# First attention of a fused two-layer kernel: VectorE reads the scores of group 0 after the first stack of the next batch, and not after the second

## The chip, the cores and the metric

One Trainium2 chip, of which the program uses one core. The metric is device time in microseconds (us) of one execution. The core has five engines that take their instructions in order and wait for each other by semaphores: TensorE (PE, with its weight loads PEld), VectorE (DVE), ScalarE (ACT), GpSimd (POOL) and SyncE (SP), which here issues DMA transfers.

## The reference

Two layers over x of shape (8, 256, 128), each an attention against a context and a mixture of experts. The change is in the first attention, which is causal, has 16 heads of 8 and adds relative scores:

```python
q = (jnp.einsum('bsd,ed->bse', query, Wq) + bq).reshape(B, S, H, dh).transpose(0, 2, 1, 3)
k = (jnp.einsum('bsd,ed->bse', key, Wk) + bk).reshape(B, S, H, dh).transpose(0, 2, 1, 3)
QEr = jnp.einsum('bhsd,ld->bhsl', q, Er_s)
Srel = _skew(QEr)
QK = jnp.einsum('bhsd,bhtd->bhst', q, k)
attn = (QK + Srel) / math.sqrt(dh)
attn = jnp.where(causal[None, None], attn, -jnp.inf)
attn = jax.nn.softmax(attn, axis=-1)
out = jnp.einsum('bhst,bhtd->bhsd', attn, v)
```

The result is added to x, and the first experts, the second attention and the second experts follow.

## The kernel before

The first attention loops over 8 batches (b = 0 to 7), and in each over 4 groups of 4 heads (g = 0 to 3). Each engine has an order of its own, written out by hand, and in it the work for batch b lies between pieces of the work for batch b+1. These pieces matter here:

- **Chunks.** TensorE's `chunk(b+1, p, c)` (L609) projects two groups into one of the two banks of `ring`: c = 0 and 1 are queries, 2 and 3 are keys. ScalarE's `chunk` (L465) writes their rounded part to `high` (L472), and VectorE's `stack(b+1, p, c)` (L321, instructions at L331) reads the bank and `high` and writes `a_qst` (c = 0, 1) or `a_kst` (c = 2, 3). This says "stack 0" to "stack 3" for them. Each adds one to `stack_ready`.
- **The ring.** TensorE's `fill(b, n)` (L587) hands out a bank when what lay in it two fills earlier was read. For chunk 2 that is stack 0, for chunk 3 it is stack 1; for the first relative product it is stack 2, and for the second it is stack 3.
- **Scores.** TensorE's `scores(b, p, g, fills)` (L639, matmuls at L647) makes three fills per group, f = 0, 1, 2, in the two banks of `scb`; f = 2 takes the bank of f = 0, so it waits until VectorE has read f = 0 (`t_ready`). VectorE's `scores(b, p, g)` (L336, L348) adds the relative scores and takes the maximum of each row: four short instructions for f = 0, two longer ones each for f = 1 and f = 2.
- **After the scores.** GpSimd subtracts the maximum (`less_max`, L273), TensorE transposes (L656), ScalarE takes the exponential (L505), TensorE weights the values (L672).
- **Relative scores.** TensorE's `relative` (L636) for batch b+1, copied out by ScalarE (L497, `a_qe`), written to DRAM by SP (L195) and read back skewed (L212, `a_tr`). ScalarE's copy of group 2 waits for the write of group 0 from the same buffer.
- **Lending.** At (b, n) in `LENT`, TensorE lends the bank of fill n to the routing of the first experts before the fill itself (`lend`, L596). One of them is (7, 4), the bank of chunk 3 of batch 7, in the pass b = 6.

At the turn from one batch to the next the orders are these. TensorE: chunk 0 of b+1 (issued in the pass before), weighting, chunk 1, scores f = 0 and 1 of group 0, eight transposes, chunk 2, scores f = 2, four transposes, chunk 3, weighting, scores f = 0 and 1 of group 1, relative products of b+1. VectorE: stack 0, stack 1, scores of group 0 (three fills), stack 2, stack 3, scores of group 1.

Of the kernel before, what the change touches and what calls it, by code (L numbers as in the profile page):

```python
# [30 lines left out]
def after(eng, sem, count):  # L31

    if not (isinstance(count, int) and count <= 0):
        eng.wait_ge(sem, count)
# [43 lines left out]
def relative_attention(nc, X, ident, bank, x_dram, d, rel, ahead):  # L78
# [4 lines left out]
    with ExitStack() as ctx:  # L83
# [3 lines left out]
        def sem(name):  # L87
            return ctx.enter_context(nc.semaphore("a0_" + name))
# [52 lines left out]
        stack_ready = sem("stack_ready")  # L141
# [9 lines left out]
        XT, CHUNK, RELATIVE, VALUES, FILLS = 0, 1, 5, 5 + 3 * G, 6 + 3 * G  # L151

        def bank_of(fill):
            return ring[fill % 2]
# [144 lines left out]
        def _(dve):  # L299
            def statistics(b, p):  # L300
                dve.wait_ge(x_in[min(b, 1)], 16 if b else 32)
                after(dve, rstd_ready, b - 1)
                for t in range(IT):
                    ins = nc.vector.bn_stats(stats[:, p, t, :], tokens(X, b, t))
                ins.then_inc(bn_raw, 1)
                dve.wait_ge(bn_raw, b + 1)
                for t in range(IT):
                    ins = nc.vector.bn_aggr(mv[:, p, t, :], stats[:, p, t, :])
                ins.then_inc(bn_mean, 1)
                dve.wait_ge(bn_mean, b + 1)  # L310
                nc.vector.tensor_scalar(veps[:, p, :], mv[:, p, :, 1], EPS, None, ALU.add).then_inc(var_ready, 1)

            def normalize(b, p):
                dve.wait_ge(rstd_ready, b + 1)
                after(dve, ring_full, FILLS * (b - 2) + XT + 1)
                for t in range(IT):
                    ins = nc.vector.tensor_scalar(xn[:, p, t, :], tokens(X, b, t), mv[:, p, t, 0:1],
                                                  rstd[:, p, t:t + 1], ALU.subtract, ALU.mult)
                ins.then_inc(xn_ready, 1)

            def stack(b, p, c):  # L321

                dve.wait_ge(ring_read, FILLS * b + CHUNK + c + 1)
                to = (qst[:, p] if c < 2 else kst[:])[:, 2 * (c % 2):2 * (c % 2) + 2, :]
                if c < 2:
                    after(dve, sc_full, 12 * (b - 1))
                else:
                    after(dve, kmask_in, 64 * b)
                for j in range(2):
                    g = 2 * (c % 2) + j  # L330
                    ins = nc.vector.scalar_tensor_tensor(  # L331
                        to[:, j, :], bank_of(CHUNK + c)[:, j * S:j * S + S], (bqR if c < 2 else bkR)[:, g:g + 1],
                        high[:, c % 2, j, :].bitcast(F32), ALU.add, ALU.subtract)
                ins.then_inc(stack_ready, 1)

            def scores(b, p, g):  # L336

                u = 4 * b + g
                after(dve, tm_ready, 2 * (u - 1))
                dve.wait_ge(tr_in[g], 16 * IT * (b + 1))  # L340
                for f in range(3):
                    dve.wait_ge(sc_full, 3 * u + f + 1)
                    src = scb[(g + f) % 2]
                    for k in range(HH if f == 0 else 2):
                        hh = k if f == 0 else 2 * (f - 1) + k
                        n = P if f == 0 else S
                        c = slice(0, P) if f == 0 else slice(P, P + S)
                        ins = nc.vector.tensor_tensor_reduce(  # L348
                            out=T[:, g % 2, hh, c], in0=src[:, k * n:k * n + n], in1=tr[:, g, hh, c],
                            scale=1.0, scalar=LOWEST, op0=ALU.add, op1=ALU.max,  # L350
                            accum_out=rowmax[:, g % 2, min(f, 1), hh:hh + 1])
                    ins.then_inc(t_ready, 1)

            def less_max(b, g):
                u = 4 * b + g
                dve.wait_ge(tm_ready, 2 * u)
                after(dve, tt_full, 3 * (u - 1))
                for t in range(IT):
                    c = slice(0, P) if t == 0 else slice(P, P + S)
                    dve.wait_ge(t_ready, 3 * u + 1 + 2 * t)  # L360
                    nc.vector.tensor_tensor(
                        Tm[:, g % 2, :, c], T[:, g % 2, :, c],
                        rowmax[:, g % 2, t, :].unsqueeze(2).to_broadcast([P, HH, P * (t + 1)]),
                        ALU.subtract).then_inc(tm_ready, 1)

            def output(b, p):

                after(dve, x_new, b)
                for t in range(IT):
                    dve.wait_ge(o_full, IT * b + t + 1)  # L370
                    o = outp[t][:].rearrange("p (h e) -> p h e", e=QUAD)
                    nc.vector.reciprocal(rden[:, t, :], o[:, :, DH]).then_inc(rden_ready, 1)
                    dve.wait_ge(rden_ready, IT * b + t + 1)
                    nc.vector.tensor_tensor(att[:, t, :].rearrange("p (h e) -> p h e", e=DH), o[:, :, 0:DH],
                                            rden[:, t, :].unsqueeze(2).to_broadcast([P, H, DH]),
                                            ALU.mult).then_inc(att_ready, 1)
                dve.wait_ge(att_ready, IT * b + IT)
                dve.wait_ge(x_biased, b + 1)
                nc.vector.tensor_tensor(tokens(X, b, 0, IT), tokens(X, b, 0, IT),
                                        att[:].rearrange("p t d -> p (t d)"), ALU.add).then_inc(x_new, 1)  # L380
# [22 lines left out]
            def routing(b, g):  # L403

                if (b, g) in FINAL:
                    dve.wait_ge(x_new, FINAL[b, g])
                for _ in range(SHARED.get((b, g), 0)):
                    next(ahead["vector"])

            for b in range(B):  # L410
                p = b % 2
                begun, more, further = b >= 1, b + 1 < B, b + 2 < B
                if more:
                    stack(b + 1, 1 - p, 0)
                    stack(b + 1, 1 - p, 1)
                scores(b, p, 0)
                if more:
                    stack(b + 1, 1 - p, 2)
                    stack(b + 1, 1 - p, 3)
                routing(b, 0)  # L420
                scores(b, p, 1)
                if further:
                    statistics(b + 2, p)
                if not more:
                    less_max(b, 1)
                routing(b, 1)
                scores(b, p, 2)
                if not more:
                    less_max(b, 2)
                if begun:  # L430
                    output(b - 1, 1 - p)
                if further:
                    normalize(b + 2, p)
                routing(b, 2)
                scores(b, p, 3)
                if not more:
                    less_max(b, 3)
                routing(b, 3)
# [145 lines left out]
        def _(pe):  # L584
# [11 lines left out]
            def lend(b, n):  # L596

                if (b, n) in LENT:
                    pe.wait_ge(ring_read, FILLS * b + n - 1)
                    next(ahead["tensor"])  # L600

            def xT(b, p):
# [95 lines left out]
            for b in range(B):  # L698
                p = b % 2
                begun, more, further = b >= 1, b + 1 < B, b + 2 < B  # L700
                n = b + 1, 1 - p
# [6 lines left out]
                if more:  # L708
                    lend(b + 1, 4)
# [18 lines left out]
                if (b + 1, 10) in LENT:  # L728
                    scores(b, p, 2, two)
                    lend(b + 1, 10)  # L730
                    transposed(b, 1, two)
                    relative(*n, 1, third)
                    relative(*n, 2, two)
                else:
                    if more:
                        relative(*n, 1, third)
                    scores(b, p, 2, two)
                    if more:
                        relative(*n, 2, two)
                    transposed(b, 1, two)  # L740
# [10 lines left out]
                if more:  # L751
                    lend(b + 1, 14)
# [2009 lines left out]
```

## Time and profile before

| | before |
|---|---|
| runs | 614.49, 616.99, 618.14 us; median 616.99 |
| profiled execution | 615.65 us, span 613.8 us |
| TensorE busy | 536.6 us (87%) |
| VectorE busy | 421.7 us (69%) |
| ScalarE busy | 385.4 us (63%) |
| GpSimd busy | 263.4 us (43%) |
| first attention, stack 0 of batch 1 to batch 7 | from 31.69 to 187.13 us of the span |

The profiled execution took 1.85 us more than its span. A row of the timeline gives the start, the busy time, the engine, the line and what was written and read; a bracket at its end gives the idle time before it on its engine and what ended that. Rows marked x2, x4 or x8 are merged instructions. The seven turns in the first attention (stack 0 of batches 1 to 7) begin at 31.69, 55.28, 83.15, 107.16, 134.36, 159.93 and 187.13 us, and from the second on stack 1 follows stack 0 by 1.85 us and stack 2 follows stack 1 by 3.07 us in each.

### The profile page before, as it was taken

Reading aid. Unit: us, or ns where it says so; the run is one execution under the profiler, and the core shown is the slowest. Engines: PE = TensorE matmul, PEld = TensorE weight load, DVE = VectorE, ACT = ScalarE, POOL = GpSimd, SP = SyncE. Lnnn points to the kernel's source line nnn. Section 1 sums busy time; section 2 is a strip of 40 time slices with the busy share of each in tenths; the row PEclk is TensorE's granted clock in tenths of the full one; section 3 lists DMA queues with packets and bytes.
Section 4 is the critical chain, followed back from the end, with each engine's and each line's share of the span. In section 5 each row is a group of like instructions: output and inputs, shape, how many; then the busy total and the mean of one; then the engine's idle time right before and its main releaser. Section 6 shows DMA issues by size and latency. Waiting matters only on the chain. (4 is left out here: it accounts for less than half of the span.)

```text
span 613.8 us, 11815 instructions
## 1 busy us (share of the span) xinstructions
PE 536.6 (87%) x3456; PEld 373.3 (61%) x3456; DVE 421.7 (69%) x1474; ACT 385.4 (63%) x828; POOL 263.4 (43%) x249
## 2 busy tenths in 40 slices
PE   4788789888887876897996999999999888999997
PEld 2456566566655654675885566666666556676764
DVE  3286567758766777662864888888888675878864
ACT  2567577776776643663684778678778754455443
POOL 6245446636553883474624503220021403554543
PEclk9689899999999899997998999999999998999999
DMA  9899999898977795564423210120410101000000
GB/s 276 235 332 314 264 305 274 277 301 261 302 220 243 217 333 184 128 175 120 119 52 77 74 38 24 45 61 1 131 35 9 28 1 40 1 18 0 20 18 17
DMA packets 106990, 85.46 MB, mean 139 GB/s; under 512 B 7440, under 2 KB 102672, under 8 KB 106800
## 3 DMA queue, kind: packets, MB, share of 16 engines
q1 hardware_dynamic: 97456, 76.89, 42.8%
q0 software_dynamic: 2192, 4.72, 2.6%
q10 hardware_dynamic: 7280, 3.09, 1.8%
q8 instruction: 30, 0.49, 0.3%
q14 instruction: 32, 0.26, 0.1%
HBM read 39.86 MB, written 36.44 MB: 124 GB/s over the span
## 5 line engine op out<-in xcount | busy, mean ns | idle before, releaser
L273 POOL TENSOR_TENSOR a_Tm<-a_T,a_rowmax 128x512 f32<-128x512 f32 (+1 forms) x58 | 85.0, 1468 | 92.8 <-DVE a_rowmax L348 90.1
L1614 DVE TENSOR_REDUCE a_nmax<-bank 128x2 f32<-128x512 f32 x128 | 87.1, 695 | 21.4 <-PE bank L1839 13.7
L1736 ACT ACTIVATE a_PT<-bank 128x512 f32<-128x512 f32 x128 | 73.9, 608 | 36.9 <-PE bank L1856 36.8
L348 DVE CUSTOM_DVE_ANT_0 a_T<-bank,a_tr 128x128 f32<-128x128 f32 (+1 forms) x256 | 75.4, 353 | 16.9 <-PE bank L647 13.9
L497 ACT COPY a_qe<-bank 128x512 f32<-128x512 f32 x96 | 54.8, 596 | 33.1 <-PE bank L636 29.0
L2520 PE MATMUL bank<-m_s_xparts,m_s_parts 128*128 128x512 f32 x216 | 67.7, 450 | 0.9 <-PEq L2005 0.9
L505 ACT ACTIVATE a_PT<-bank 128x512 f32<-128x512 f32 x96 | 54.7, 608 | 15.2 <-PE bank L656 14.4
L1856 PE MATMUL bank<-a_qm,a_kmask 128*128 128x256 f32 x256 | 62.4, 326 | 1.7 <-DVE a_qm L1623 1.1
L2202 POOL TENSOR_TENSOR m_s_hid<-m_s_scaled,m_s_bcS 128x512 f32<-128x512 f32 x32 | 41.1, 1289 | 49.3 <-DVE m_s_scaled L2340 43.2
L656 PE MATMUL bank<-identity,a_Tm 128*128 128x128 f32 x384 | 53.8, 276 | 6.6 <-ACT a_PT L505 4.4
L1856 PEld LDWEIGHTS bank<-a_qm,a_kmask 128*128 128x128 f32 x256 | 41.9, 189 | 26.7 <-issue 17.2
L1839 PE MATMUL bank<-a_kmask,a_qst 128*128 128x512 f32 x128 | 54.7, 429 | 2.3 <-PEq L1393 1.1
L656 PEld LDWEIGHTS bank<-identity,a_Tm 128*128 128x128 f32 x384 | 44.5, 141 | 15.8 <-issue 5.1
L2520 PEld LDWEIGHTS bank<-m_s_xparts,m_s_parts 128*128 128x128 f32 x216 | 41.0, 194 | 19.1 <-issue 12.1
L636 PE MATMUL bank<-a_ErM,a_qst 128*128 128x512 f32 x96 | 43.1, 473 | 10.3 <-ACT a_qe L497 5.6
L647 PE MATMUL bank<-a_kmask,a_qst 128*128 128x512 f32 x96 | 39.9, 470 | 10.8 <-DVE a_rowmax L348 9.5
L1873 PE MATMUL bank<-a_PT,a_vaug 128*32 128x256 f32 x512 | 40.3, 391 | 1.4 <-ACT a_PT L1736 1.4
L2419 ACT ACTIVATE m_s_tanh<-bank 128x512 f32<-128x512 f32 x36 | 21.5, 598 | 31.5 <-PE bank L2520 30.6
L1005 POOL DMA_INDIRECT m_slots<-m_s_xn,m_s_index x32 | 32.8, 1024 | 17.0 <-issue 8.6
L331 DVE SCALAR_TENSOR_TENSOR a_qst<-bank,a_bqR,a_high 128x256 fp32r<-128x256 f32 x32 | 14.0, 480 | 36.9 <-ACT a_high L472 36.9
L916 POOL DMA_INDIRECT m_s_xn<-m_slots_out,m_s_index x32 | 31.4, 981 | 15.9 <-issue 8.7
L2329 DVE SCALAR_TENSOR_TENSOR m_s_gated<-m_s_tanh,bank 128x512 f32<-128x512 f32 x36 | 24.6, 684 | 18.4 <-ACT m_s_tanh L2419 18.3
(215 smaller groups left out, 1143.8 us busy)
## 6 DMA issues: line engine op xcount, KB each, us to landing
relative_scores<-a_qe SPq DMA_DIRECT2D x32, 512.0 KB, 5.4
a_tr<-relative_scores SPq DMA_DIRECT2D x32, 512.0 KB, 6.2
relative_scores<-a_qe SPq DMA_DIRECT2D x32, 256.0 KB, 4.8
a_tr<-relative_scores SPq DMA_DIRECT2D x32, 256.0 KB, 4.4
a_kmask<-a_kst SPq DMA_DIRECT2D x64, 128.0 KB, 4.3
m_s_xt<-m_slots SPq DMA_DIRECT2D x22, 128.0 KB, 2.2
m_slots_out<-m_s_ys ACTq DMA_DIRECT2D x22, 128.0 KB, 1.8
m_slots<-m_s_zeros SPq DMA_DIRECT2D x6, 384.0 KB, 7.6
```

The costliest lines, as they stand in the source:

```text
L273: nc.gpsimd.tensor_tensor(Tm[:, g % 2, :, c], T[:, g % 2, :, c], rowmax[:, g % 2, t, :].unsqueeze(2).to_broadcast([P, HH, P * (t + 1)]), A ...
L348: ins = nc.vector.tensor_tensor_reduce(out=T[:, g % 2, hh, c], in0=src[:, k * n:k * n + n], in1=tr[:, g, hh, c], scale=1.0, scalar=LOWEST, ...
L497: nc.scalar.copy(to, src).then_inc(ring_read, 1)
L505: nc.scalar.activation(to, ttb[(g + f) % 2][:].rearrange("p (h i) -> p h i", i=P), ACT.Exp, scale=SCALE).then_inc(pt_ready, 1)
L636: nc.tensor.matmul(to[:], qst[:, p, g, t * P:t * P + P], er, start=True, stop=True).then_inc(ring_full, 1)
L656: ins = nc.tensor.transpose(ttb[(g + f) % 2][:, hh * P:hh * P + P], Tm[:, g % 2, hh, f * P:f * P + P], ident[:])
L1614: nc.vector.tensor_reduce(nmax[:, g % 2, f // 2, c:c + QUAD + 1:QUAD], score_bank(u, f)[:].rearrange("p (h j) -> p h j", j=S), AX.X, ALU.m ...
L1736: nc.scalar.activation(PT[:, g % 2, f].rearrange("p j i -> p (j i)"), stb[f % 2][:], ACT.Exp, scale=SCALE).then_inc(pt_ready, 1)
L1839: nc.tensor.matmul(score_bank(G * b + g, f)[:], qst[:, p, g, t * P:t * P + P], kmask[p][:, 2 * k:2 * k + 2, g, :], start=True, stop=True). ...
L1856: ins = nc.tensor.matmul(stb[f % 2][:, jt * S:jt * S + S], kmask[p][:, f, g, jt * P:jt * P + P], qm[:, g % 2, :], start=True, stop=True)
L2202: nc.gpsimd.tensor_tensor(hid[:, n % (LAG + 1), :], scaled[:, m % 2, :], bcS[:, m % 2, :], ALU.mult).then_inc(hid_weighed, 1)
L2520: ins = nc.tensor.matmul(to, parts[:, which, wp, i, :], x[:, xp, :], start=(n == 0), stop=(n == 2))
```

## The change

VectorE's order at the turn changes: `scores(b, p, 0)` now comes between stack 0 and stack 1. TensorE's order stays. Since the lent bank (7, 4) is the one from which stack 1 reads, and stack 1 is later now, `lend` has one more wait, which is for stack 1 in that one place.

```diff
@@ VectorE, the loop over batches
                 if more:
                     stack(b + 1, 1 - p, 0)
-                    stack(b + 1, 1 - p, 1)
                 scores(b, p, 0)
                 if more:
+                    stack(b + 1, 1 - p, 1)
                     stack(b + 1, 1 - p, 2)
                     stack(b + 1, 1 - p, 3)
                 routing(b, 0)
@@ TensorE, lend
                 if (b, n) in LENT:
                     pe.wait_ge(ring_read, FILLS * b + n - 1)
+                    if 0 <= n - 2 - CHUNK < 4:
+                        pe.wait_ge(stack_ready, 4 * b + n - 2 - CHUNK + 1)
                     next(ahead["tensor"])
```

VectorE's program at the first turn, before: the two query stacks (`a_qst`, two instructions each), then the first reads of the scores.

```order
26 L331 SCALAR_TENSOR_TENSOR a_qst<-bank,a_bqR,a_high 128x256 [waits a0_ring_read]
27 L331 SCALAR_TENSOR_TENSOR a_qst<-bank,a_bqR,a_high 128x256
28 L331 SCALAR_TENSOR_TENSOR a_qst<-bank,a_bqR,a_high 128x256 [waits a0_ring_read]
29 L331 SCALAR_TENSOR_TENSOR a_qst<-bank,a_bqR,a_high 128x256
30 L348 ISA a_T,a_rowmax<-bank,a_tr 128x128 [waits a0_sc_full,a0_tr_in0]
```

VectorE at the same place with the change, from the last fill of the scores (`a_T`, 128x256) on.

```order
40 L348 ISA a_T,a_rowmax<-bank,a_tr 128x256 [waits a0_sc_full]
41 L348 ISA a_rowmax 128x1
42 L348 ISA a_T,a_rowmax<-bank,a_tr 128x256
43 L348 ISA a_rowmax 128x1
44 L331 SCALAR_TENSOR_TENSOR a_qst<-bank,a_bqR,a_high 128x256 [waits a0_ring_read]
45 L331 SCALAR_TENSOR_TENSOR a_qst<-bank,a_bqR,a_high 128x256
46 L331 SCALAR_TENSOR_TENSOR a_kst<-bank,a_bkR,a_high 128x256 [waits a0_kmask_in,a0_ring_read]
```

The second pair of `a_qst` (stack 1) has moved from ahead of the scores to behind all three fills of them, and stands directly ahead of the keys' stacks (`a_kst`).

TensorE at the same turn, the same rows in both kernels: scores f = 0 and 1, chunk 2, scores f = 2, chunk 3 and scores of group 1 (the eight and four transposes lie between them from the second turn on).

```order
28 L647 MATMUL bank<-a_kmask,a_qst 128x512 [waits a0_kmask_in]
29 L647 MATMUL bank<-a_kmask,a_qst 128x512
30 L620 MATMUL bank<-a_ctxT,a_WkR 128x256 [waits a0_ctx_in1,a0_stack_ready,a0_ring_read]
31 L620 MATMUL bank<-a_ctxT,a_WkR 128x256
32 L647 MATMUL bank<-a_kmask,a_qst 128x512 [waits a0_t_ready,a0_kmask_in]
33 L620 MATMUL bank<-a_ctxT,a_WkR 128x256 [waits a0_stack_ready,a0_ring_read]
34 L620 MATMUL bank<-a_ctxT,a_WkR 128x256
```

Nothing moved on TensorE, but its row 33 (chunk 3) waits for stack 1, which VectorE now reaches only after reading what row 32 writes.

## Rows read from the trace of the kernel before

**Rows 1.** The page's part 1: busy us (share of the span) xinstructions.

```profile
PE 536.6 (87%) x3456; PEld 373.3 (61%) x3456; DVE 421.7 (69%) x1474; ACT 385.4 (63%) x828; POOL 263.4 (43%) x249
```

**Rows 2.** Windows of two batches: stretch, us, busy by engine, PEclk, DMA share, GB/s.

```profile
55.28:83.15 27.87, 23.08 (x168) 16.61 (x167) 16.66 (x84) 18.24 (x36) 13.14 (x10) 0.94 0.99 294
83.15:107.16 24.01, 21.58 (x168) 15.19 (x167) 17.84 (x94) 18.05 (x36) 13.08 (x10) 1.00 0.95 282
```

**Rows 3.** Timeline, VectorE, the turn at 107 us (pass b = 3).

```profile
107.16 0.88 DVE L331 SCALAR_TENSOR_TENSOR a_qst<-bank,a_bqR,a_high 128x256 fp32r<-128x256 f32 x2 [2.21 <-ACT a_high L472]
109.01 0.88 DVE L331 SCALAR_TENSOR_TENSOR a_qst<-bank,a_bqR,a_high 128x256 fp32r<-128x256 f32 x2 [0.97 <-ACT a_high L472]
109.80 0.28 DVE L348 CUSTOM_DVE_ANT_0 a_T<-bank,a_tr 128x128 f32<-128x128 f32 x1
...
111.39 0.42 DVE L348 CUSTOM_DVE_ANT_0 a_T<-bank,a_tr 128x256 f32<-128x256 f32 x1
...
112.08 0.87 DVE L331 SCALAR_TENSOR_TENSOR a_kst<-bank,a_bkR,a_high 128x256 fp32r<-128x256 f32 x2
...
113.74 0.88 DVE L331 SCALAR_TENSOR_TENSOR a_kst<-bank,a_bkR,a_high 128x256 fp32r<-128x256 f32 x2 [0.79 <-ACT a_high L472]
```

**Rows 4.** Timeline, TensorE and ScalarE, the same turn.

```profile
107.56 0.82 PE L647 MATMUL bank<-a_kmask,a_qst 128*128 128x512 f32 x2
...
109.09 1.03 PE L620 MATMUL bank<-a_ctxT,a_WkR 128*128 128x256 f32 x4
...
110.87 0.48 PE L647 MATMUL bank<-a_kmask,a_qst 128*128 128x512 f32 x1 [0.75 <-DVE a_rowmax L348]
...
111.62 1.03 PE L620 MATMUL bank<-a_ctxT,a_WkR 128*128 128x256 f32 x4
...
112.69 1.02 ACT L472 ACTIVATE a_high<-bank,a_bkL,a_low 128x256 fp32r<-128x256 f32 x2 [0.21 <-PE bank L620]
...
114.76 0.47 PE L636 MATMUL bank<-a_ErM,a_qst 128*128 128x512 f32 x1 [0.43 <-DVE a_kst L331]
```

**Rows 5.** Timeline, TensorE, the first turn (stack 0 at 31.69 us).

```profile
32.96 1.83 PE L620 MATMUL bank<-a_ctxT,a_WkR 128*128 128x256 f32 x4
...
35.57 1.02 PE L620 MATMUL bank<-a_ctxT,a_WkR 128*128 128x256 f32 x4
```

**Rows 6.** Timeline, TensorE, the turn at 187 us, where a bank is lent.

```profile
191.15 0.20 PE L1283 MATMUL bank<-m_s_chosen,m_s_before 128*128 128x72 f32 x1
...
193.77 1.10 PE L620 MATMUL bank<-a_ctxT,a_WkR 128*128 128x256 f32 x4 [1.04 <-ACT m_s_rank L1184]
```

**Rows 7.** Timeline, ScalarE and SP: relative scores copied, written, and waited for.

```profile
40.66 0.61 ACT L497 COPY a_qe<-bank 128x512 f32<-128x512 f32 x1
...
45.84 0.96 SPq L212 DMA_DIRECT2D a_tr<-relative_scores  x2
...
64.85 0.59 ACT L497 COPY a_qe<-bank 128x512 f32<-128x512 f32 x1
...
70.23 0.58 ACT L497 COPY a_qe<-bank 128x512 f32<-128x512 f32 x1 [1.90 <-DMA relative_scores<-a_qe]
...
71.48 0.91 SPq L212 DMA_DIRECT2D a_tr<-relative_scores  x2
...
92.72 0.59 ACT L497 COPY a_qe<-bank 128x512 f32<-128x512 f32 x1
...
96.84 1.27 SPq L212 DMA_DIRECT2D a_tr<-relative_scores  x2
```

**Rows 8.** Timeline, TensorE, the first scores of the last batch.

```profile
214.86 0.74 PE L647 MATMUL bank<-a_kmask,a_qst 128*128 128x512 f32 x2 [1.13 <-DMA a_kmask<-a_kst]
```

**Rows 9.** Windows of 2 us, columns as in rows 2.

```profile
72.00:74.00 2.00, 1.27 (x6) 1.30 (x7) 0.00 (x0) 1.64 (x5) 0.29 (x1) 0.53 0.77 180
74.00:76.00 2.00, 2.00 (x12) 1.64 (x11) 0.96 (x4) 0.51 (x1) 0.00 (x0) 0.61 1.05 307
110.00:112.00 2.00, 1.25 (x8) 1.06 (x8) 2.00 (x15) 1.47 (x4) 1.04 (x1) 1.00 1.09 364
```

## Prediction

> **What bounds the kernel now.** I read the page first. TensorE is busy 87% of the span, VectorE 69%, ScalarE 63% [rows 1], so no engine is full, and what an edit is worth hangs on the waits of its place. The change touches the first attention alone, so I next took windows from one stack 0 to the next. A batch takes 24 to 28 us, in which TensorE is busy 21.58 of 24.01 us in one and 23.08 of 27.87 in another, with the DMA engines at 0.95 and 0.99 of their time [rows 2]. The reader should see two candidates for the bound: a loop through TensorE and its helpers, and the DMA.
>
> Then the timeline of one turn, 107 to 115 us, walked backwards. The second relative product starts at 114.76, released by stack 3, after 0.43 us of idle TensorE [rows 4]. Stack 3 starts at 113.74, after VectorE idled 0.79 us for ScalarE's `high` [rows 3]. That `high` starts at 112.69, released by chunk 3, and chunk 3 starts at 111.62 behind scores f = 2 and four transposes [rows 4]. Scores f = 2 starts at 110.87, after 0.75 us of idle TensorE, because VectorE reads f = 0 only from 109.80, behind stack 1 [rows 3, 4]. So the turn is one chain: stack 1, read f = 0, scores f = 2, chunk 3, `high`, stack 3, relative product. From there I followed the chain to the next stack 0 in this batch: relative copies and exponentials on ScalarE and products and transposes on TensorE alternate. I found no idle time there that both engines share, so a later stack 3 makes a later next turn, unless a DMA landing was the later of two things waited for.
>
> **The change, part by part.** Nothing is added or removed but one wait; the cost lies in the order. I work the same turn out anew, from stack 0 at 107.16.
>
> *What comes earlier.* The two score matmuls start at 107.56 and take 0.82 us [rows 4]. The last read of the group started 0.52 us after its matmul (110.87 to 111.39) [rows 3, 4], so f = 0 is readable at about 108.1, and stack 0 ends at 107.16 + 0.88 = 108.04. The read of f = 0 starts at about 108.2 where it was 109.80: 1.6 us earlier. The 0.75 us for which TensorE waited is then gone, and scores f = 2 runs right after chunk 2, at 109.09 + 1.03 = 110.12 where it was 110.87 [rows 4].
>
> *What comes later.* f = 2 can be read from 110.12 + 0.52 = 110.64. Until then VectorE, which takes its instructions in order, has read f = 1 and stands still, and stack 1, whose inputs have been ready since 109.01 [rows 3], stands behind that wait. The read of f = 2 takes 112.08 - 111.39 = 0.69 us [rows 3]. Stack 1 runs from 111.33 to 112.21 (0.88). Stack 2 follows at about 112.12, where it was 112.08: no matter. But chunk 3 needs the bank that stack 1 reads. It started at 111.62; its weights can now load from about 112.3, so its matmuls start at about 112.4, 0.8 us later. The third matmul of the scores, 0.75 us earlier, only moves TensorE's idle time from ahead of it to ahead of chunk 3. `high`, released by chunk 3 with just 0.21 us of idle time before [rows 4], moves with it, and so do stack 3, the relative product and VectorE's scores of group 1, which stand behind stack 3. Queued behind chunk 3 on TensorE are weighting, the scores of group 1 and the first relative product, all 0.8 us later. GpSimd gets group 0 about 1.6 us earlier, but the transposes that take its result stand behind the second relative product in TensorE's order, so that gives nothing.
>
> *The seven turns.* The distances of stack 0, 1, 2 are the same in six of them, so the 0.8 holds for the turns at 83, 107, 134 and 160 us: 4 x 0.8 = 3.2.
>
> At 187 us the lent bank makes it more. The routing matmuls start at 191.15 [rows 6], behind scores f = 2 alone. They now wait for stack 1, which ends 5.05 us after stack 0 (112.21 - 107.16), at 187.13 + 5.05 = 192.18: about 1.1 later, and the ranks they make release chunk 3 at 193.77 [rows 6]. Term: 1.1.
>
> At 31.69 us chunk 2 ends at 32.96 + 1.83 = 34.79 [rows 5]. So scores f = 2 starts there, is read from 35.31, stack 1 runs 36.0 to 36.9, and chunk 3 starts at about 37.0 instead of 35.57 [rows 5]: 1.4 later. Behind this turn the chain meets a landing. The write that follows the copy at 40.66 lands by 45.84, when SP issues the read that waits for it, 4.57 us after the copy's end; the shortest such stretch is 96.84 - 93.31 = 3.53 [rows 7]. If the write has backlog ahead of it, the landing moves by only 1.4 - 1.04 = 0.36; if none, by 1.4. I take 0.9.
>
> At 55.28 us the 0.8 meets more slack: ScalarE idled 1.90 us for a landing at 70.23, and the second write landed by 71.48, 6.04 us after the copy that began at 64.85 ended [rows 7], 2.5 us over the shortest. With the DMA engines at 0.99 [rows 2], I think it waits in their queues and lands when it did. Bounds 0 and 0.8; I take 0.2, near the first, since 2.5 is three times the delay.
>
> After 207 us the last batch waits for DMA again, 1.13 us for the masked keys at 214.86 [rows 8]. Its issue moves with the chain, yet the transfers may have backlog of their own. Bounds: nothing given back, or the whole 1.1 of the lent turn; I take 0.4 back, nearer to nothing.
>
> *Sum.* 3.2 + 1.1 + 0.9 + 0.2 - 0.4 = 5.0 us. Against the profiled execution's own 615.65 that is 620.65. That execution lies 1.34 below the median of the runs, 616.99, against which it is 622.0. I say 621.5. With every bound low: 3.2 + 1.1 + 0.36 + 0 - 1.1 = 3.6; high: 3.2 + 1.1 + 1.4 + 0.8 = 6.5.
>
> **The clock.** TensorE ran at 0.53 and 0.61 of full speed, 1.2 GHz for most of it, in 72 to 76 us, after it had idled through most of 70 to 72; in 110 to 112 us, where it was busy 1.25 of 2 us, the grant stayed 1.00, the 2.4 GHz level [rows 9]. In the new order the hole ahead of chunk 3 is about 1.3 us long (four transposes end near 111.0) and the 0.75 us hole before it closes, so I expect 1.00 there. The Trainium skill, "TensorE: Matmul & The Clock Gate" (Part 1), says an idle array falls back to half rate until activity releases it. By that rule alone each turn would be suspect; the 110 to 112 row speaks against it for holes of this size.
>
> **The rivals.**
>
> *The DMA paces it all.* The engines are at 0.95 even in the batch without a large wait [rows 2]. If write and read-back backlogs absorb the shift everywhere as at 55 us, only the lent turn or nothing is left: 616 to 618. For it: the shares. Against: at 96.84 the write landed 3.53 us after its copy, with no backlog to hide in, and in the batch after 107 us I found no DMA wait. 0.22.
>
> *Not slower: the slow-clock stretch at 72 to 76 us goes away.* With landings fixed at 70.23 and 71.48 and TensorE's work ahead of them 0.8 us later, its idle stretch is 0.8 us shorter, and may leave the clock up. Worth 2 x (1 - 0.53) + 2 x (1 - 0.61) = 1.7 us [rows 9]. It decides only if the shifts are absorbed too: 615.65 - 1.7 = 613.9. Alone it turns 5.0 into 3.3. 0.08 for the whole.
>
> *The hole brings the clock down at each turn.* Some 1.7 us more at each of seven, 12 us: near 633. 0.04, since the row at 110 us denies it. This is what the page named above would do.
>
> *The change does what its order says:* stack 1 held behind f = 2, chunk 3 held behind stack 1, and the loop carries it on. 0.66, own range 618.7 to 625.
>
> **How the numbers follow.** Half a per cent, 3.1 us, is about what a measurement of this kernel can tell from no change. The forecast's sum is below that bound in about one case of ten, with the clock gain or more absorption. Slower: 0.6 of the 0.66, the 0.04, and a little of the absorbed case: 0.65. Faster: 0.06, from the not-slower rival with luck in the other slow stretches. Same: 0.29. The range reaches down to the absorbed case, 616.5, and up to 626, past the high sum, for waits I did not see in six turns.
>
> **What would show it.** In the changed profile: the second pair of `a_qst` 4.1 to 4.2 us after the first in each turn, where it was 1.85; the wait of `a_T` for the score matmul up by about 0.8 in each; TensorE's wait for `a_rowmax` at scores f = 2 gone, and a new wait of chunk 3 (L620) for `a_qst`, 1 us or more in each turn; stack 3 at 7.4 us after stack 0 instead of 6.58; GpSimd's first subtraction 1.6 us earlier. The batches from 83 to 187 us grow by 0.8 each, the one from 55 to 83 by less. I am wrong if those periods stay although stack 3 is later (then slack that I did not find), or if chunk 3 is not later.

## The result, and the profile after

| | before | after |
|---|---|---|
| median of the runs | 616.92 us (8 runs, 614.49 to 618.4) | 620.76 us (8 runs, 620.03 to 626.06) |
| ratio to before, 95% interval | | 1.0075, 1.0047 to 1.0103 |
| profiled execution, span | 615.65, 613.8 us | 621.01, 619.2 us |
| stack 0 of batch 7 | 187.13 us | 188.53 us |
| last update of `X` in the first attention (L379) | 241.63 us | 244.12 us |

The change makes the kernel slower. The medians are 3.8 us apart; the ratio, which compares runs side by side, says 4.6 us (2.9 to 6.4). In the changed kernel the lines from L598 on are two higher (L620 is L622, L647 is L649, L656 is L658). The page's part 1 of after shows as little as it did before [rows 1]:

```profile
PE 540.4 (87%) x3456; PEld 375.4 (61%) x3456; DVE 422.4 (68%) x1474; ACT 384.8 (62%) x828; POOL 263.0 (42%) x249
```

The timeline of VectorE in after, at the turn that answers to [rows 3]; stack 0 starts at 106.85:

```profile
106.85 0.88 DVE L331 SCALAR_TENSOR_TENSOR a_qst<-bank,a_bqR,a_high 128x256 fp32r<-128x256 f32 x2 [2.20 <-ACT a_high L472]
108.02 0.29 DVE L348 CUSTOM_DVE_ANT_0 a_T<-bank,a_tr 128x128 f32<-128x128 f32 x1 [0.29 <-PE bank L649]
...
110.09 0.42 DVE L348 CUSTOM_DVE_ANT_0 a_T<-bank,a_tr 128x256 f32<-128x256 f32 x1 [0.45 <-PE bank L649]
...
110.79 0.87 DVE L331 SCALAR_TENSOR_TENSOR a_qst<-bank,a_bqR,a_high 128x256 fp32r<-128x256 f32 x2
111.58 0.86 DVE L331 SCALAR_TENSOR_TENSOR a_kst<-bank,a_bkR,a_high 128x256 fp32r<-128x256 f32 x2
114.00 0.88 DVE L331 SCALAR_TENSOR_TENSOR a_kst<-bank,a_bkR,a_high 128x256 fp32r<-128x256 f32 x2 [1.55 <-ACT a_high L472]
```

Read the times as distances from stack 0. The read of f = 0 comes after 1.17 us, where it was 2.64. Then VectorE stands 0.45 us for the third scores matmul, with stack 1 ready behind that wait; stack 1 starts after 3.94 us (was 1.85) and stack 3 after 7.15 (was 6.58). TensorE and ScalarE in the same turn of after, which answer to [rows 4]:

```profile
108.79 1.03 PE L622 MATMUL bank<-a_ctxT,a_WkR 128*128 128x256 f32 x4
109.47 0.59 PE L649 MATMUL bank<-a_kmask,a_qst 128*128 128x512 f32 x1
109.89 0.60 PE L658 MATMUL bank<-identity,a_Tm 128*128 128x128 f32 x4
111.80 1.10 PE L622 MATMUL bank<-a_ctxT,a_WkR 128*128 128x256 f32 x4 [1.31 <-DVE a_qst L331]
...
112.94 1.02 ACT L472 ACTIVATE a_high<-bank,a_bkL,a_low 128x256 fp32r<-128x256 f32 x2 [1.42 <-PE bank L622]
```

L622 is the chunks, L649 the scores, L658 the transposes. The hole ahead of the third scores matmul (0.75 us) is gone, and one of 1.31 us stands ahead of chunk 3, which now starts 4.95 us after stack 0 and not 4.46. ScalarE's `high` for it starts 6.09 after it, not 5.53. The batches answer to [rows 2]; these are the windows of after from one stack 0 to the next:

```profile
55.61:82.23 26.62, 21.75 (x168) 15.32 (x167) 16.52 (x85) 18.03 (x36) 13.14 (x10) 1.00 0.97 294
82.23:106.85 24.62, 21.59 (x168) 15.27 (x167) 17.88 (x95) 17.94 (x36) 13.07 (x10) 1.00 0.99 296
```

The second is 0.61 us longer than before, with nearly the same busy times. The next three are 0.57, 0.56 and 0.58 us longer: 27.77, 26.13 and 27.78 us from one stack 0 to the next, where the starts given ahead of the prediction make 27.20, 25.57 and 27.20. The first is shorter by 1.25 us, at a granted clock of 1.00 where it was 0.94.

The lent turn in after (stack 0 at 188.53), TensorE, which answers to [rows 6]:

```profile
191.15 0.58 PE L649 MATMUL bank<-a_kmask,a_qst 128*128 128x512 f32 x1
193.43 0.27 PE L1285 MATMUL bank<-m_s_chosen,m_s_before 128*128 128x72 f32 x1 [1.70 <-ACT a_high L472]
...
196.12 2.05 PE L622 MATMUL bank<-a_ctxT,a_WkR 128*128 128x256 f32 x4 [1.04 <-ACT m_s_rank L1186]
198.10 1.51 PE L674 MATMUL bank<-a_PT,a_vaug 128*32 128x256 f32 x16
```

The routing matmul stands 4.90 us after stack 0 (was 4.02), chunk 3 7.59 (was 6.64). The bracket of the first names `high`; in the program the matmul stands behind the added wait for stack 1, which runs from 192.46 us, 3.93 after stack 0, and ends directly ahead of it. Then chunk 3 takes 2.05 us and not 1.10, and stack 3 comes 10.73 us after stack 0 and not 8.84. Windows of 2 us in after show why (the first decimal behind the busy times is the granted clock):

```profile
194.00:196.00 2.00, 1.08 (x10) 0.84 (x9) 0.12 (x1) 0.80 (x3) 0.52 (x1) 0.82 0.90 284
196.00:198.00 2.00, 1.88 (x4) 1.18 (x4) 0.00 (x0) 0.00 (x0) 0.00 (x0) 0.50 0.06 14
198.00:200.00 2.00, 2.00 (x18) 1.06 (x18) 0.74 (x2) 1.02 (x2) 0.00 (x0) 0.50 0.00 0
200.00:202.00 2.00, 2.00 (x7) 1.52 (x7) 1.76 (x10) 0.77 (x2) 0.00 (x0) 0.50 0.00 0
```

From 196 to 202 us TensorE was granted 0.50, the lower level of 1.2 GHz.

### The profile page after: what moved, and what is told of

Read it like the earlier page. It is cut to its first block and busy times, and to the rows that moved or that the text cites. A ratio compares the mean times of both kernels' runs of the same rounds, so it can differ in the third digit from the quotient of the medians.

```text
span 619.2 us, 11815 instructions
## 1 busy us (share of the span) xinstructions
PE 540.4 (87%) x3456; PEld 375.4 (61%) x3456; DVE 422.4 (68%) x1474; ACT 384.8 (62%) x828; POOL 263.0 (42%) x249
## 5 line engine op out<-in xcount | busy, mean ns | idle before, releaser
L658 PE MATMUL bank<-identity,a_Tm 128*128 128x128 f32 x384 | 53.8, 276 | 5.9 <-ACT a_PT L505 3.2
L658 PEld LDWEIGHTS bank<-identity,a_Tm 128*128 128x128 f32 x384 | 44.5, 141 | 16.1 <-issue 5.6
L649 PE MATMUL bank<-a_kmask,a_qst 128*128 128x512 f32 x96 | 40.5, 477 | 4.1 <-DVE a_rowmax L348 3.3
L1316 PE MATMUL bank<-m_s_W,m_s_xT 128*128 x92 | 38.0, 536 | 0.0
```

The source lines that it names most:

```text
L658: ins = nc.tensor.transpose(ttb[(g + f) % 2][:, hh * P:hh * P + P], Tm[:, g % 2, hh, f * P:f * P + P], ident[:])
```

## The experiments

Twelve kernels, each in five rounds beside the kernel before on the same chip. Theory A, which I start from: the price is the order at each turn, stack 1 behind f = 2 and chunk 3 behind stack 1. Theory B: scatter, or something outside the turns.

| | what differs from before | median us | ratio, 95% interval |
|---|---|---|---|
| e1 | the change again | 620.1 | 1.0053, 1.0026 to 1.0081 |
| e2 | stack 1 between f = 1 and f = 2 | 613.77 | 0.9956, 0.9930 to 0.9982 |
| e3 | stack 1 between f = 0 and f = 1 | 612.1 | 0.9932, 0.9905 to 0.9959 |
| e4 | the change in all passes but b = 6 | 618.14 | 1.0020, 0.9994 to 1.0047 |
| e5 | the change in b = 6 alone | 618.45 | 1.0041, 1.0017 to 1.0064 |
| e6 | the change in b = 1 alone | 617.38 | 1.0030, 1.0001 to 1.0059 |
| e7 | the change in b = 2 to 5 | 617.86 | 1.0035, 1.0016 to 1.0055 |
| e8 | the change, third scores matmul ahead of chunk 2 | 617.6 | 1.0020, 0.9994 to 1.0046 |
| e9 | the added wait alone | 616.35 | 0.9994, 0.9963 to 1.0025 |
| e10 | e5, third matmul ahead of chunk 2 in b = 6 | 616.31 | 1.0024, 0.9987 to 1.0061 |
| e11 | e3, third matmul ahead of chunk 2 | 613.78 | 0.9954, 0.9925 to 0.9984 |
| e12 | stacks and reads by turns | 612.8 | 0.9938, 0.9910 to 0.9965 |

The kernel before had medians of 616.13 (beside e1 to e4), 616.69 (e5 to e8) and 616.4 us (e9 to e12). In the kernels of the experiments the lines are up to a few higher again; the tiles named in a row say which piece it is.

**e1 to e4.** e1 is the changed kernel as it is. The diffs here and below are against it unless said otherwise, so every one of these kernels has the added wait. e2 and e3 put stack 1 at another place among the three reads; e3 is

```diff
                 if more:
                     stack(b + 1, 1 - p, 0)
-                scores(b, p, 0)
+                scores(b, p, 0, range(0, 1))
                 if more:
                     stack(b + 1, 1 - p, 1)
+                scores(b, p, 0, range(1, 3))
+                if more:
                     stack(b + 1, 1 - p, 2)
```

with a `fills` argument of VectorE's `scores`, and e2 has `range(0, 2)` and `range(2, 3)`. e4 keeps the old order where b is 6:

```diff
                     stack(b + 1, 1 - p, 0)
+                    if not (b != 6):
+                        stack(b + 1, 1 - p, 1)
                 scores(b, p, 0)
                 if more:
-                    stack(b + 1, 1 - p, 1)
+                    if b != 6:
+                        stack(b + 1, 1 - p, 1)
```

> The changed kernel once more, to see which parts of its profile repeat. Theory A (the turns are slower by their order) expects stack 0 to stack 3 at 7.1 us in the turns at 82, 107, 135 and 161 us again, the batch from 56 to 82 us near 26.6 with the clock at 1.00 in 72 to 76 us, stack 3 of the lent turn 10 to 11 us after stack 0, and a ratio of 1.005 to 1.010. Theory B (most of the loss arises behind the first attention by chance of the clock) expects the distance gained between 231 us and the end, 3 us in the first profile, to be different by 2 us or more here.

> The group's fills f = 0 and 1 are read, then stack 1, then f = 2. Theory A: what costs is that stack 1 stands behind the wait for scores f = 2. Here it starts about 2.7 us after stack 0, chunk 3 at about 3.75 (4.95 with the change, 4.46 before), stack 3 at about 5.95 (7.15 and 6.58). Four ordinary turns at 0.65 below before, the first and the lent one at 0.3 to 0.4, the one at 55 us absorbed by landings: 3.3 us faster than before, ratio 0.992 to 0.998. Theory B, the turns do not matter to the total: ratio 0.998 to 1.010 whatever chunk 3 does.

> Only f = 0 is read ahead of stack 1, then stack 1, f = 1, f = 2. Theory A: stack 1 starts about 2.0 us after stack 0, and chunk 3 is then limited by TensorE's own order at about 3.65, so stack 3 comes at 5.9, within 0.1 us of the kernel with f = 0 and 1 ahead; ratio to before 0.992 to 0.998, the same as that kernel within 0.002. If it is slower than that kernel by 0.3% or more, reading f = 1 early has a worth of its own that A does not have.

> The change at all turns but the one with the lent bank (pass b = 6), where the old order stays. Theory A: that turn took 1.9 us of the loss (stack 3 at 10.73 instead of 8.84 us after stack 0) and the slow clock behind it a part; without it the ratio is 1.000 to 1.005, and stack 3 comes 8.8 us after stack 0 there. Theory B: still 1.006 or more.

e1 shows the loss again, 3.3 us (1.6 to 5.0), with stack 3 at 7.13 us after stack 0 in the turn at 105 us and at 10.81 us in the lent one. B was right in one thing: the part behind the first attention did differ by more than 2 us between the two profiles (below), but e1's profiled execution, in which it was as short as before, still took 618.42 us against 615.65. The batch from 55 us took 25.58 us, and not near the 26.6 expected. e3 is the order of after with stack 1 taken from behind f = 2; VectorE in its turn at 104.38 us:

```profile
104.38 0.88 DVE L331 SCALAR_TENSOR_TENSOR a_qst<-bank,a_bqR,a_high 128x256 fp32r<-128x256 f32 x2 [2.20 <-ACT a_high L475]
105.54 0.29 DVE L349 CUSTOM_DVE_ANT_0 a_T<-bank,a_tr 128x128 f32<-128x128 f32 x1 [0.29 <-PE bank L652]
...
106.39 0.87 DVE L331 SCALAR_TENSOR_TENSOR a_qst<-bank,a_bqR,a_high 128x256 fp32r<-128x256 f32 x2
107.18 0.41 DVE L349 CUSTOM_DVE_ANT_0 a_T<-bank,a_tr 128x256 f32<-128x256 f32 x1
...
108.60 0.88 DVE L331 SCALAR_TENSOR_TENSOR a_kst<-bank,a_bkR,a_high 128x256 fp32r<-128x256 f32 x2
110.00 0.88 DVE L331 SCALAR_TENSOR_TENSOR a_kst<-bank,a_bkR,a_high 128x256 fp32r<-128x256 f32 x2 [0.52 <-ACT a_high L475]
```

Stack 1 starts 2.01 us after stack 0, nearly where it did before, the read of f = 0 keeps its early place, and on TensorE nothing is left of either hole:

```profile
106.98 0.58 PE L652 MATMUL bank<-a_kmask,a_qst 128*128 128x512 f32 x1
107.40 0.60 PE L661 MATMUL bank<-identity,a_Tm 128*128 128x128 f32 x4
107.84 1.03 PE L625 MATMUL bank<-a_ctxT,a_WkR 128*128 128x256 f32 x4
```

Chunk 3 starts at 3.46 us after stack 0 and stack 3 at 5.62, where 3.65 and 5.9 were expected. In e2 stack 3 stands at 5.91. This distance goes with the change of the last three ordinary batches, from one stack 0 to the next (before: 27.20, 25.57, 27.20); e8, e11 and e12 are described further down:

| | stack 3 after stack 0 | against before | change of the batches |
|---|---|---|---|
| e3 | 5.62 | -0.96 | -0.95, -0.95, -0.95 |
| e2 | 5.91 | -0.67 | (28.17, clock at 0.62 and 0.52 in 120 to 124 us), -0.67, -0.67 |
| e12 | 5.70 | -0.88 | (28.25, clock down to 0.50 in 120 to 126 us), -0.17, -0.59 |
| e11 | 6.07 | -0.51 | -0.51, -0.46, -0.50 |
| before | 6.58 | | |
| e8 | 6.66 | +0.08 | +0.11, +0.09, +0.12 |
| after | 7.15 | +0.57 | +0.57, +0.56, +0.58 |

In all of them but e12 what stack 3 gains or loses, these batches gain or lose. This is theory A, shown with both signs. The exception, e12, has the last read of group 0 behind stack 2, and in its batch from 132.60 us the third scores matmul of group 1 waits 1.21 us and stands 9.67 us after stack 0; in e3, in the batch from 130.63 us, it stands at 8.88:

```profile
142.27 0.50 PE L654 MATMUL bank<-a_kmask,a_qst 128*128 128x512 f32 x1 [1.21 <-DVE a_rowmax L349]
```

```profile
139.51 0.50 PE L652 MATMUL bank<-a_kmask,a_qst 128*128 128x512 f32 x1 [0.89 <-DVE a_rowmax L349]
```

That is 0.79 us, and e12's batch is 0.78 us longer than e3's. So the distance of stack 3 counts as long as nothing behind it becomes later. The batch before these, from 83 us, does not follow the distance so closely either: it grew by 0.61, 0.31, 0.69 and 0.29 us in after, e1, e4 and e7, with stack 3 at 7.13 or 7.14 us in all four. ScalarE's copy waits there for the landing of a write in after and e4 (0.23 and 0.30 us) and not in e1 and e7.

e4 left 1.2 us of the 3.3 that e1 lost (intervals -0.4 to 2.9 and 1.6 to 5.0), which points to the one lent turn, though the intervals overlap. e2 and e3 are not told apart by their times.

**e5 to e8.** e5, e6 and e7 are e4's diff with `b == 6`, `b == 1` and `2 <= b <= 5` in the place of `b != 6`. e8 has the changed order on VectorE and, on TensorE,

```diff
                 scores(b, p, 0, two)
                 if begun:
                     transposed(b - 1, 3, two)
-                if more:
-                    chunk(*n, 2)
                 scores(b, p, 0, third)
+                if more:
+                    chunk(*n, 2)
```

> Only the pass with b = 6 (the turn at 187 us) has the changed order; all others are as before. Theory A (order and clock at each turn): the stacks 0 come up to 187 us where they did before, stack 3 of that turn 10.7 us after stack 0 instead of 8.8, TensorE's clock falls from about 194 us instead of from 201, and what reaches the first X update is 1 to 2 us: time 617.2 to 618, ratio 1.002 to 1.003. Theory B (the price comes from elsewhere, or is scatter): ratio 1.000, first attention ends where it did.

> Only the pass with b = 1 (the turn at 55 us) has the changed order. Theory A: stack 3 comes 7.1 us after stack 0 in that turn instead of 6.6, but the granted clock at 72 to 76 us is 1.00 instead of 0.53 and 0.61, so that the period to the next stack 0 is 25.5 to 26.6 us instead of 27.9; later periods as before; ratio 0.996 to 0.998 (613.8 to 615). Rival C (the clock's fall at 72 us is set off by something else and not by this turn's order): the fall stays, the period is 28.4, ratio 1.001.

> Only the four passes b = 2 to 5, the ordinary turns, have the changed order. Theory A: each period after them is 0.57 us longer, 2.3 us in all, the turn at 55 us keeps its slow stretch and its 27.9 us, the lent turn its stack 3 at 8.8 us: ratio 1.0035 to 1.004, 618.3 to 618.6. If the ordinary turns had slack that takes the delay up, ratio 1.000; if each costs the 0.8 us first worked out, ratio 1.005.

> The changed order on VectorE in all passes, and TensorE issues the third scores matmul of group 0 ahead of chunk 2 of the relative scores. Theory A (what costs is that the third scores matmul waits behind chunk 2, so that VectorE writes the second stack later): the third matmul begins 2.1 us after stack 0 instead of 2.6, the second stack is written at 3.4 instead of 3.9, chunk 3 begins at 4.4 to 4.5 as before the change, stack 3 comes 6.6 us after stack 0, and the time goes back to 616.5 to 617.5, less what the clock gives at 72 to 76 us (615 to 617), ratio 0.998 to 1.001. Rival (chunk 2 behind it is late in its turn, and all that follows on TensorE with it): stack 3 stays at 7.1, ratio 1.005 to 1.007.

e7 came out as worked out: 2.2 us (1.0 to 3.4), with stack 3 at 7.13 and 7.14. The turn at 55 us did not keep the slow stretch in e7, as expected, but took 25.39 us. e5 cost 2.5 us (1.0 to 3.9), where 1 to 2 were expected; stack 3 of that turn stood at 10.73 us again. e6 missed: 1.9 us slower (0.1 to 3.6) where a gain was expected. The reason for expecting one fell with e5, in which the turn at 55 us has the old order. Its windows there:

```profile
72.00:74.00 2.00, 2.00 (x22) 1.55 (x24) 1.01 (x5) 1.11 (x3) 0.79 (x1) 1.00 0.97 282
74.00:76.00 2.00, 2.00 (x27) 1.58 (x20) 2.00 (x12) 0.99 (x3) 0.08 (x1) 1.00 1.13 301
```

The clock stays up there without the change, so that its fall in the trace of before came with one execution and not with the old order as such, and the batch after 55 us then takes 25.08 us, not 27.87. The old order at that turn had 25.08, 25.39, 24.87 and 25.90 us in e5, e7, e9 and e10 (mean 25.31), the changed one 26.62, 25.58, 25.49 and 25.10 in after, e1, e4 and e6 (mean 25.70). The 0.4 between them is less than their scatter.

In e8 the third matmul starts 1.84 us after the first two, 2.24 after stack 0, and chunk 2 follows it:

```profile
105.92 0.82 PE L649 MATMUL bank<-a_kmask,a_qst 128*128 128x512 f32 x2
106.58 1.03 PE L658 MATMUL bank<-identity,a_Tm 128*128 128x128 f32 x8
107.76 0.47 PE L649 MATMUL bank<-a_kmask,a_qst 128*128 128x512 f32 x1 [0.15 <-DVE a_rowmax L348]
108.07 1.03 PE L622 MATMUL bank<-a_ctxT,a_WkR 128*128 128x256 f32 x4
108.94 0.60 PE L658 MATMUL bank<-identity,a_Tm 128*128 128x128 f32 x4
109.98 1.10 PE L622 MATMUL bank<-a_ctxT,a_WkR 128*128 128x256 f32 x4 [0.45 <-DVE a_qst L331]
```

Chunk 3 stands 4.46 us after stack 0 (105.52), where it was before the change; stack 1 comes at 3.45, stack 3 at 6.66 and the batches from 83 us on are within 0.09 to 0.13 us of before. The hole is 0.45 and not 1.31 us. Its ratio, 1.0020, lies above the 0.998 to 1.001 expected; its time, 1.2 us over before (-0.4 to 2.8), is told apart neither from before nor from the changed kernel. That this order repairs the ordinary turns rests on the distances.

**e9 to e12.** e9 has the old order and the added wait. e10 is e5 with e8's order of TensorE in the pass b = 6 alone, e11 is e3 with it in all. e12 alternates on VectorE; against e3 it differs by

```diff
                 scores(b, p, 0, range(0, 1))
                 if more:
                     stack(b + 1, 1 - p, 1)
-                scores(b, p, 0, range(1, 3))
+                scores(b, p, 0, range(1, 2))
                 if more:
                     stack(b + 1, 1 - p, 2)
+                scores(b, p, 0, range(2, 3))
+                if more:
                     stack(b + 1, 1 - p, 3)
```

> Only the added wait of TensorE on the stacks of the borrowed bank is there; VectorE's order is that of before. Every stack it asks for has been read long before, so both theories expect no difference: ratio 0.998 to 1.002, stack 1 at 1.85 and stack 3 at 8.8 us in the turn at 187 us. If the wait itself cost the time, ratio 1.002 or more.

> The changed order in the turn at 187 us alone, with the third scores matmul of group 0 ahead of chunk 2 in that turn alone. In the run with the changed order in that turn alone stack 3 came 10.7 us after stack 0 and the ratio was 1.0041. Theory A (the time lost in this turn is the delay of stack 3 and of what lies behind it on TensorE): stack 3 at 9.3, ratio 1.000 to 1.002. Rival (any changed order in this turn costs the 2.5 us, by what it does to VectorE's other work there): ratio 1.003 to 1.005.

> VectorE reads the first third of group 0 alone between stack 0 and stack 1, as in the run whose ratio was 0.993, and TensorE issues the third scores matmul ahead of chunk 2. There the third matmul was behind chunk 2, and stack 3 came at 5.6 us. If the read of the third piece is still what VectorE waits for behind stack 1, stack 3 comes at 5.2 to 5.5 and ratio 0.989 to 0.992; if chunk 2 and stack 2 behind it are what counts, stack 2 comes later than 4.2 us and ratio 0.994 to 0.998.

> VectorE takes turns: stack 0, the first read of group 0, stack 1, the second read, stack 2, the third read, stack 3. If chunk 2 is ready in the bank by 3.0 us after stack 0, stack 2 goes at 3.2 instead of 4.2, the third read at 4.0, stack 3 at 5.0 to 5.3 instead of 5.6: ratio 0.989 to 0.993. If the maximum over the three reads, which the routing and all that follows wait for, counts more, its delay of 0.3 to 0.6 us gives the time back: ratio 0.993 to 0.996.

The wait alone costs nothing that is measured. e10's interval holds both expectations: not settled. Its twelve times lie in two groups, 614.66 to 616.32 and 619.27 to 622.78 us. Stack 3 came at 9.31 us, yet the last update of `X` came 55.56 us after stack 0, as late as in e5 (55.44); e8, which has the same order in this turn and stack 3 at 9.31 too, took 54.55, so one profile of it says little. e11 gives up part of e3: with the third matmul first, chunk 2 is late, stack 2 starts at 4.67 us and not 4.22 (108.13 after 103.46, in its trace), and stack 3 0.45 us later. So chunk 2 ahead of the third matmul is right for e3's order and wrong for the changed one, by these distances; the time of e11 is not told apart from e3's. In e12 stack 2 didn't come earlier; it waits for `high`, which comes when it came:

```profile
108.57 0.88 DVE L331 SCALAR_TENSOR_TENSOR a_kst<-bank,a_bkR,a_high 128x256 fp32r<-128x256 f32 x2 [0.65 <-ACT a_high L477]
109.36 0.41 DVE L349 CUSTOM_DVE_ANT_0 a_T<-bank,a_tr 128x256 f32<-128x256 f32 x1
```

It starts 4.22 us after stack 0 (104.35), as in e3. Its time is not told apart from e3's. e3, stack 1 between the reads of f = 0 and f = 1, has the lowest median, 612.1 us, and is 4.2 us under before (2.5 to 5.9); e2, e11 and e12 are faster than before too, and the four are not told apart.

## Why the prediction was right, and where its steps missed

The sign and the mechanism held: 621.5 against 620.76, by the chain named (stack 1 behind f = 2, chunk 3 behind stack 1, the loop carries it on). That the sum of 5.0 is so near the 4.6 measured is luck: two terms were too large, the lent turn was too small, and they made up for each other.

*The ordinary turns: 3.2 predicted, about 2.3 measured.* The step that missed is "scores f = 2 runs right after chunk 2, at 109.09 + 1.03". That took the busy time of a row as the time until the next matmul can start. In after the third matmul starts 0.68 us after chunk 2 (109.47 - 108.79), inside its 1.03, so it stands 2.62 us after stack 0 and not 2.96. Until VectorE reads it, 0.62 us pass, where I had 0.52. Stack 1 is then at 3.94 and not 4.17, chunk 3 at 4.95 and not 5.24, stack 3 at 7.15 and not 7.4. What comes earlier did so by a little less than said, and gave nothing, as said: the read of f = 0 by 1.47 us and GpSimd's first subtraction by 1.46 (109.10 - 106.85 against 110.87 - 107.16), for 1.6. The delay per turn is 0.57 us and not 0.8, and 4 x 0.57 = 2.3; e7, which changes these turns alone, cost 2.2 us (1.0 to 3.4). That the loop passes the delay on whole held in the last three of the four batches, to 0.02 us, wherever the granted clock stayed at 1.00; in the one from 83 us 0.3 to 0.7 us arrived.

*The first turn: 0.9 predicted, nothing measured.* Chunk 3 is 1.0 us later after stack 0 than before (37.23 - 32.34 against 35.57 - 31.69), yet the batch takes 23.27 us, against 23.59 before and 23.27 in e9. ScalarE in e9 and in after, one row each, at the copy that waits for the written relative scores:

```profile
45.83 0.58 ACT L500 COPY a_qe<-bank 128x512 f32<-128x512 f32 x1 [0.71 <-DMA relative_scores<-a_qe]
```

```profile
46.19 0.59 ACT L497 COPY a_qe<-bank 128x512 f32<-128x512 f32 x1 [0.26 <-DMA relative_scores<-a_qe]
```

Both stand 13.85 us after stack 0 (31.98 and 32.34), and in after the idle time that the landing leaves is smaller; e9 had also waited 1.11 us at the copy before, and after did not. The other executions agree: this copy stands at 13.85 to 14.20 us in the four with the changed order here (after, e1, e4, e8), at 13.82 to 14.17 in the five with the old one whose clock stayed up behind the turn, and their batches take 23.27 to 23.63 and 23.25 to 23.59 us. The landing did not move with the copies ahead of it. The low bound of this term was 0.36 us, and I took 0.9; both were too much.

*The turn at 55 us: 0.2 predicted.* The profiled batch is 1.25 us shorter instead. That is the fallen clock of before, which e5, e7, e9 and e10 do not have in the same order. So the stretch of slow clock did go away, as that rival said, but in four of five executions it is absent with the old order too, and nothing shows that the change did it. What the turn costs stays open: 0.4 us between the means above, and e6's 1.9 us (0.1 to 3.6).

*The lent turn and what follows: 1.1 - 0.4 = 0.7 predicted, more measured.* The step up to chunk 3 nearly held: 0.88 later at the routing matmul and 0.95 at chunk 3, for 1.1. What the sum left out is the clock: it fell behind this turn, and the term had nothing for that. From stack 0 of batch 7 to the last update of `X` went 55.59 us in after, 56.36 in e1 and 55.44 in e5; with the old order there, 53.73, 53.90 and 53.87 in e4, e7 and e9, where the clock stayed up through 206 us, and 54.50 and 54.58 in before and e6, where it fell between 200 and 206. So the turn cost 1.5 to 2.6 us against those whose clock stayed up and 0.9 to 1.9 against those whose clock fell, and e5 says 2.5 us (1.0 to 3.9) in the time. Whether the 0.4 was given back can't be read off: the wait for the masked keys is shorter in after,

```profile
216.66 0.73 PE L649 MATMUL bank<-a_kmask,a_qst 128*128 128x512 f32 x2 [0.75 <-DMA a_kmask<-a_kst]
```

0.75 and not 1.13 us [rows 8], and this matmul stands 28.13 us after stack 0, where it was 27.73. But the same wait is 0.60 to 1.15 us in the five executions with the old order at this turn and 0.75 to 1.05 in after, e1 and e5, so the difference is within its scatter.

*The rivals.* The DMA paces neither the last three ordinary batches nor the whole. It does take up the delay of the first turn, and it seems to limit a gain: with the order of e2, e3 and e12 the batch after 83 us takes 23.61 or 23.62 us in all three, 0.39 us less than before, although stack 3 gained 0.67 to 0.96; ScalarE waits 0.73 us there for a landing in e3, at 94.08 us. The hole of 1.31 us did not bring the clock down in the ordinary turns: the granted clock is 1.00 in the windows of 24.62 and 27.77 us of after, and where it fell in such a batch (e1 at 122 us, e7 at 176 us) it did so some 17 us after stack 0, about where it fell at 72 us in before. In the lent turn TensorE is idle for 1.70 us, works for some 1.7 us and is idle for 1.04 us more [the rows above], and there the clock did fall, in after, e1 and e5 alike. The Trainium skill ("TensorE: Matmul & The Clock Gate", Part 1) says that an idle array drops to half rate. The trace agrees with that in the lent turn and not behind the single shorter hole of the others. With the old order the clock fell in the lent turn too, but between 14 and 15 us after stack 0 and not 6 to 8, and in two executions of five. That the changed order brings the early fall is thus likely, and not shown.

*Where the two traces mislead.* Their spans differ by 5.4 us, their last updates of `X` by only 2.5. Of the rest, 2.9 us lie behind the first attention, where nothing was changed: from that update to the end of the span went 371.8 to 377.9 us in the fourteen profiled executions, 372.2 in before and 371.8 in e1, 375.1 in after and 377.9 in e9. And 2.0 to 3.0 us of the first attention of before are the slow clock at 72 to 76 us (27.87 us for that batch, against 24.87 to 25.90 in the same order without it). Against e9, the old order without it, after is 4.4 us behind at stack 0 of batch 7 (188.53 against 184.10) and 6.2 us at the last update (244.12 against 237.97).

## What to carry to other kernels

When a block of work is moved ahead of a short one on an engine that takes its instructions in order, find the wait *inside* the block: here the first of three reads had to be early and the last had a wait, and the short one belongs between them. Work such a turn out as distances from one event, and try the places on both sides of the one proposed. Take a loss of clock in a single trace for a property of the kernel only after a second trace has it.

## What the runs showed of the hardware

- A matmul of 128x512 behind four of 128x256 started 0.68 us after them in each ordinary turn of after, though their row has 1.03 us of busy time. The row after it started 0.42 us later, against its own 0.58 or 0.59. The end of a row is not where the next one starts.
- A hole of 1.31 us in a turn left the granted clock at 1.00; two holes, 1.70 and 1.04 us, with 1.7 us of work between them were followed by 0.50, or 1.2 GHz, in three executions of three (after, e1, e5). It lasted some 6 us in after and under 4 us in e5; four matmuls of a chunk took 2.05 us in it and not 1.10.
- The same program kept or lost the clock at the same place from one execution to another: in 124 to 126 us it was 0.50 in e1 and 1.00 in after, which are one program, and the batch there took 29.41 us in the one and 27.77 in the other.
